# Attention masks added on VectorE with the score maximum, whole-array head outputs, and a new load and instruction order

**Profile.** How to read it: one execution, slowest core, us unless ns; L and a number is a source line. 1 busy time by engine, 2 the same in 40 slices (tenths; PEclk the granted TensorE clock), 3 DMA queues, 4 the chain that set the end, 5 groups by cost and what they waited for, 6 DMA issues and landing times.

```text
span 259.9 us, 6288 instructions; the slowest of 8 cores (257.7 to 259.9 us)
## 1 busy us (share of the span) xinstructions
PE 240.3 (92%) x2442; PEld 179.8 (69%) x2442; DVE 180.1 (69%) x400; ACT 179.4 (69%) x558; POOL 149.5 (58%) x160
## 2 busy tenths in 40 slices
PE   0299999999999999999998999999999999999991
PEld 0178745997565588855796776678775597898881
DVE  2419145867798978998896456987565987544685
ACT  1016865460968947998678998588998698897440
POOL 4350650365436998859978323998621998743222
PEclk9999999999999999999999999999999999999999
DMA  6992000000000000013011000030200001300011
GB/s 110 350 318 79 1 3 3 5 0 0 3 0 3 0 4 3 4 31 70 11 24 30 4 0 3 0 74 9 45 0 3 0 3 29 76 4 10 13 40 40
DMA packets 7733, 9.11 MB, mean 35 GB/s; under 512 B 3736, under 2 KB 5400, under 8 KB 7576
## 3 DMA queue, kind: packets, MB, share of 16 engines
q1 hardware_dynamic: 6984, 7.79, 11.4%
q10 hardware_dynamic: 720, 0.93, 1.0%
HBM read 5.57 MB, written 0.52 MB: 23 GB/s over the span
## 4 chain that ended last, share of the span: by engine, by line
PE 77%; ACT 14%; DVE 4%; DMA 3%; issue 1%; ACTq 0%; POOLq 0%; POOL 0%; DVEq 0%
PE bank L614 14%; PE bank L604 8%; ACT work L1048 7%; PE bank L509 6%; PE bank L521 6%; PE bank L624 4%; PE bank L646 4%; PE bank L656 4%; PE bank L576 3%; PE bank L550 3%; DMA x_in<-x 3%; PE bank L668 3%; PE bank L690 3%; PE bank L679 2%; PE bank L680 2%; ACT L1073 2%
## 5 line engine op out<-in xcount | busy, mean ns | idle before, releaser
L906 POOL TENSOR_TENSOR rotr<-prod 128x1024 f32<-128x1024 f32 x16 | 37.9, 2367 | 22.5 <-DVE prod L1251 21.3
L1048 ACT ACTIVATE work<-bank,nbias 128x128 f32<-128x128 f32 x128 | 45.6, 387 | 4.6 <-DVE nbias L1266 4.6
L614 PE MATMUL bank<-wqkv_sb,work 128*128 128x512 f32 x96 | 46.3, 607 | 0.5 <-ACT work L1017 0.4
L1251 DVE TENSOR_TENSOR prod<-bank,rot 128x1024 f32<-128x1024 f32 x32 | 38.5, 1213 | 8.2 <-ACT sqr L1025 7.4
L922 POOL TENSOR_TENSOR work<-work,rden 128x1024 f32<-128x1024 f32 x16 | 30.3, 1897 | 15.6 <-DVE rden L1278 15.6
L916 POOL TENSOR_TENSOR rotr<-rotr,rs 128x1024 f32<-128x1024 f32 x16 | 30.4, 1902 | 6.1 <-ACT rs L1032 5.1
L1048 ACT ACTIVATION_READ_ACCUMULATOR work<-bank,nbias 128x1 f32 x128 | 29.1, 228 | 0.0
L1266 DVE TENSOR_REDUCE nbias<-bank 128x4 f32<-128x512 f32 x32 | 21.3, 680 | 9.3 <-PE bank L646 9.2
L614 PEld LDWEIGHTS bank<-wqkv_sb,work 128*128 128x128 f32 x96 | 16.5, 189 | 15.1 <-issue 13.2
L1025 ACT ACTIVATE sqr<-bank 128x512 f32<-128x512 f32 x32 | 19.0, 605 | 6.3 <-PE bank L614 6.1
L869 POOL TENSOR_SCALAR veps<-stats 128x2 f32<-128x2 f32 x24 | 4.6, 193 | 31.2 <-DVE stats L1128 30.9
(11 more groups left out here) (139 smaller groups left out, 578.2 us busy)
## 6 DMA issues: line engine op xcount, KB each, us to landing
work<-v SPq DMA_DIRECT2D x16, 128.0 KB, 2.3
wqkv_sb<-wqkv_in SPq DMA_DIRECT2D x1, 1536.0 KB, 11.0
w_sb<-w_in SPq DMA_DIRECT2D x1, 684.0 KB, 13.2
mw<-mlstm_w_in SPq DMA_DIRECT2D x2, 256.0 KB, 8.2
mw<-mlstm_w_in ACTq DMA_DIRECT2D x2, 256.0 KB, 8.9
wo_sb<-wo_in SPq DMA_DIRECT2D x1, 512.0 KB, 12.2
out<-stream SPq DMA_DIRECT2D x8, 64.0 KB, 1.6
stream<-stream SPq DMA_DIRECT2D x8, 56.0 KB, 2.1
```

What stands on the lines that cost most here:

```text
L614: T.matmul(use.tile[:, :], sT[b][:, t * P:(t + 1) * P], wqkv_sb[:, l - 1, w * HD:(w + 1) * HD], start=True, stop=True))
L906: g.tensor_tensor(rotr[j][:, :, :, :].rearrange("p w h (u e) -> p (w h) u e", u=2), first, second, ALU.add)\
L1048: ins = A.activation(probs[b][t][:, h, :], use.tile[:, j * P:(j + 1) * P], ACT.Exp, bias=nbias[b][:, t, h:h + 1], accum_out=rsum[b][:, t, ...
L1251: V.tensor_tensor(prod[j][:, :, w, :, :], src, tab, ALU.mult).then_inc(use.free, 1)
```

**Old kernel.**

| what | value |
|---|---|
| TensorE busy, share of the span | 240.3 us, 92% |
| VectorE busy | 180.1 us, 69% |
| ScalarE busy | 179.4 us, 69% |
| GpSimd busy | 149.5 us, 58% |
| TensorE's first matmul starts | 11.03 us |
| TensorE busy from 11.00 to 254.50 us | 240.3 of 243.5 us |
| score maximum on VectorE, 128x512, 32 times | 21.3 us, 680 ns each |
| granted TensorE clock | 0.993 to 0.999 on all cores |

**Computes.**

```python
# mLSTM, per head, over time t (the kernel uses its matrix form, with decays as weights)
C = f * C + i * outer(v, k);  n = f * n + i * k
h = (C @ q) / max(abs(n @ q), 1) * sigmoid(o);  x = x + norm(h) @ W_out.T

# each of 2 layers, windows of 64 tokens; a window sees itself and the window before it
q, k, v = split(shift_token(x) @ wqkv);  q, k = rotary_xpos(l2norm(q), l2norm(k))
sim  = einsum('bhwid,bhwjd->bhwij', q * 8, k)         # 64 rows x 128 columns
mask = (i < j) | (i > j + WINDOW) | (j == -1)
attn = softmax(where(mask, -max, sim));  out = einsum('bhwij,bhwjd->bhwid', attn, v)
x = x + out @ wo;  a, g = split(norm(shift_token(x)) @ w1 + b1);  x = x + (a * gelu(g)) @ w2 + b2
```

**Patch.** In the attention scores, TensorE no longer writes the mask into the bank; every score matmul now covers 128 columns and starts its own sum. VectorE reads each head's 128x128 scores with the mask tile, adds them, multiplies by -1, takes the minimum into the bias, and writes the negated masked scores to SBUF, where ScalarE takes its exponential with a scale of -1 in place. The bank is freed by VectorE instead of ScalarE. In the mLSTM head outputs, one matmul with 128 weight columns takes the place of two with 64. The loads of x and of the mLSTM weights are given out anew over the two load queues. GpSimd no longer makes the bfloat16 identity. The table of slots and the string of banks are new; of the table, only the lines on the start and on one head output are shown.

```diff
--- before.py
+++ after.py
@@ -63,120 +63,120 @@
...
-        "x_stats": (None, None, (  4,   0,   2,   1), (  3,   1,   4,   2), None),
-        "heads_k": (( 10,   1,  41,   7), None, ( 12,  11,  33,  10), None, None),
-        "x_norm": (None, None, (  6,   3,   7,   5), None, None),
...
+        "x_stats": (None, None, (  1,   0,   2,   4), (  2,   1,   3,   4), None),
+        "heads_k": ((  8,   1,  36,  10), None, ( 10,  12,  30,  11), None, None),
+        "x_norm": (None, None, (  5,   3,   6,   7), None, None),
...
-        "heads_out0": (( 25,  27,  78,  58), None, ( 22,  20,  60,  46), None, None),
...
+        "heads_out0": (( 26,  27,  82,  51), None, ( 19,  23,  65,  40), None, None),
...
@@ -283,7 +283,6 @@
 
 
         ident = sb("ident", [P, P])
-        ident_bf = sb("ident_bf", [P, P], BF16)
         first_band = sb("first_band", [P, P], BF16)
         band = sb("band", [P, P], BF16)
         sel = sb("sel", [SPLIT * GR, GR], BF16)
@@ -404,7 +403,7 @@
         ss_ready = counts("sums_of_squares_ready")
         norms_ready = counts("inverse_norms_ready")
         rot_ready = counts("rotated_ready")
-        max_ready = counts("score_max_ready")
+        sums_ready = counts("row_sums_ready")
         inv_ready = counts("inverse_sums_ready")
         probs_ready = counts("probabilities_ready")
         gelu_ready = counts("gelu_ready")
@@ -572,16 +571,10 @@
                     use = claim((b, l, f"heads_out{2 * t + g2}"))
                     for j in range(4):
                         h = 4 * g2 + j
-                        for a in (0, WINDOW):
-                            last = T.matmul(use.tile[a:a + WINDOW, j * (D + 1):(j + 1) * (D + 1)],
-                                            weights[b][:, h, t * P + a:t * P + a + WINDOW], v[b][:, 0, h, :],
-                                            start=True, stop=t == 0)
-                        if t == 0:
-                            continue
-                        for a in (0, WINDOW):
-                            last = T.matmul(use.tile[a:a + WINDOW, j * (D + 1):(j + 1) * (D + 1)],
-                                            weights[b][:, h, SEQ + a:SEQ + a + WINDOW], v[b][:, 1, h, :],
-                                            start=False, stop=True)
+                        o = use.tile[:, j * (D + 1):(j + 1) * (D + 1)]
+                        last = T.matmul(o, weights[b][:, h, t * P:(t + 1) * P], v[b][:, 0, h, :], start=True, stop=t == 0)
+                        if t == 1:
+                            last = T.matmul(o, weights[b][:, h, SEQ:DW], v[b][:, 1, h, :], start=False, stop=True)
                     full(use, to_dve, last)
 
                 def outputs_T(b, l, t):
@@ -625,26 +618,16 @@
                         full(use, to_act, last)
 
                 def attention_scores(b, l, t):
-
-
-                    once.wait(masks_ready, 1)
                     wait_evacuated(made[b, l, "rotated0"] + made[b, l, f"rotated{t}"])
                     uses = [claim((b, l, f"scores{2 * t + i}")) for i in range(2)]
                     outs = [use.tile[:, :].rearrange("p (h t) -> p h t", h=4) for use in uses]
-                    for i in range(2):
-                        rows = slice(i * D, (i + 1) * D)
-                        for a in (0, WINDOW):
-                            seen = first_band if t == 0 and a == 0 else band
-                            T.matmul(outs[i][a:a + WINDOW, :, :], ident_bf[rows, rows],
-                                     seen[rows, :].unsqueeze(1).broadcast_to([D, 4, P]), start=True, stop=False)
                     for j in range(4):
                         for i in range(2):
                             q, k = head_rows(qT[b], 2 * j + i), head_rows(kT[b], 2 * j + i)
                             for a in (0, WINDOW):
                                 at = 0 if t == 0 else WINDOW + a
-                                n = WINDOW if t == 0 and a == 0 else P
-                                last = T.matmul(outs[i][a:a + WINDOW, j, 0:n], q[:, t * P + a:t * P + a + WINDOW],
-                                                k[:, at:at + n], start=False, stop=j == 3)
+                                last = T.matmul(outs[i][a:a + WINDOW, j, :], q[:, t * P + a:t * P + a + WINDOW],
+                                                k[:, at:at + P], start=True, stop=True)
                             if j == 3:
                                 full(uses[i], to_dve, last)
 
@@ -752,9 +735,8 @@
 
             @block.sync
             def _(sp):
-                for b in (0, 2):
-                    sp.dma_start(x_in[b][:, :, :], xv[b]).then_inc(x_loaded[b].sem, 16)
-                for j in (1, 2):
+                sp.dma_start(x_in[0][:, :, :], xv[0]).then_inc(x_loaded[0].sem, 16)
+                for j in (1, 0, 2):
                     sp.dma_start(mw[:, j, :], mlstm_w[:, j, :]).then_inc(mw_loaded[j], 16)
                 sp.dma_start(bias_n[:, :], bias_rows).then_inc(bias_loaded, 16)
                 sp.dma_start(w_out_raw, w_out_in).then_inc(raw_loaded, 16)
@@ -831,21 +813,19 @@
                     ins.then_inc(sel_ready, 1)
 
                 def masks(b, l):
-                    g.tensor_copy(ident_bf[:, :], ident[:, :])
                     link(g.memset(first_band[:, :], 0.0))
                     link(g.memset(band[:, :], 0.0))
 
                     half = first_band[0:WINDOW, :]
                     link(g.affine_select(out=half, in_=half, compare_op=ALU.is_ge, fill=MASKED,
                                          base=0, pattern=[[-1, P]], channel_multiplier=1))
-                    link(g.tensor_copy(first_band[WINDOW:P, :], half))
-
                     half = band[0:WINDOW, :]
                     link(g.affine_select(out=half, in_=half, compare_op=ALU.is_ge, fill=MASKED,
                                          base=WINDOW, pattern=[[-1, P]], channel_multiplier=1))
                     link(g.affine_select(out=half, in_=half, compare_op=ALU.is_ge, fill=MASKED,
                                          base=0, pattern=[[1, P]], channel_multiplier=-1))
                     link(g.tensor_copy(band[WINDOW:P, :], half))
+                    link(g.tensor_copy(first_band[WINDOW:P, :], half))
                     pool.sem_inc(masks_ready, 1)
 
                 def scale_weights(b, l):
@@ -1043,12 +1023,12 @@
 
                 def softmax(b, l, t, i):
                     use = made[b, l, f"scores{2 * t + i}"][0]
-                    act.wait_ge(max_ready[b].sem, max_ready[b].next())
+                    act.wait_ge(use.free, use.value)
                     for j, h in enumerate(heads_of(i)):
-                        ins = A.activation(probs[b][t][:, h, :], use.tile[:, j * P:(j + 1) * P], ACT.Exp,
-                                           bias=nbias[b][:, t, h:h + 1],
+                        part = probs[b][t][:, h, :]
+                        ins = A.activation(part, part, ACT.Exp, bias=nbias[b][:, t, h:h + 1], scale=-1.0,
                                            accum_out=rsum[b][:, t, h:h + 1])
-                    ins.then_inc(use.free, 1)
+                    ins.then_inc(sums_ready[b].sem, 1)
 
                 def probs_T(b, l, k):
                     use = made[b, l, f"probs{k}"][0]
@@ -1061,11 +1041,10 @@
                     A.activation(gel[b][0:m, k, :], wait_full(use)[0:m, 0:SEQ], ACT.Gelu,
                                  bias=b1_c[0:m, 2 * (l - 1) + 1, k:k + 1]).then_inc(gelu_ready[b].sem, 1)
 
-                act.dma_start(x_in[1][:, :, :], xv[1]).then_inc(x_loaded[1].sem, 16)
+                for b in (1, 2, 3):
+                    act.dma_start(x_in[b][:, :, :], xv[b]).then_inc(x_loaded[b].sem, 16)
                 act.dma_start(cols[:, :], small).then_inc(gates_loaded, 16)
-                act.dma_start(x_in[3][:, :, :], xv[3]).then_inc(x_loaded[3].sem, 16)
-                for j in (0, 3):
-                    act.dma_start(mw[:, j, :], mlstm_w[:, j, :]).then_inc(mw_loaded[j], 16)
+                act.dma_start(mw[:, 3, :], mlstm_w[:, 3, :]).then_inc(mw_loaded[3], 16)
 
                 def load_table(later):
                     if not FUNCTIONS.get(later[0], set()) <= TABLES[tables[-1]]:
@@ -1260,11 +1239,15 @@
                     V.tensor_reduce(rs[b][:, t, :, :].rearrange("p w h -> p (w h)"), ss[b][:, t, :, :], axis=AXX, op=ALU.max)\
                      .then_inc(ss_ready[b].sem, 1)
 
-                def score_max(b, l, t, i):
-
+                def masked_max(b, l, t, i):
                     use = made[b, l, f"scores{2 * t + i}"][0]
-                    V.tensor_reduce(nbias[b][:, t, i:H:2], wait_full(use)[:, :].rearrange("p (h t) -> p h t", h=4),
-                                    axis=AXX, op=ALU.max, negate=True).then_inc(max_ready[b].sem, 1)
+                    tile = wait_full(use)
+                    once.wait(masks_ready, 1)
+                    mask = first_band if t == 0 else band
+                    for j, h in enumerate(heads_of(i)):
```

(93 more changed lines are left out.)

**Outcome.** The edit cost 1.3% of the run time.

The changed kernel takes 266.03 us (median; 265.76 to 266.28) where the kernel before took 262.85 us in the same job: ratio 1.0133, 95% interval 1.0117 to 1.0149. The profiled execution's slowest core spans 264.4 us, 4.5 us more than before. All times and ratios here are of undisturbed executions: one of the four of the last kernel under Experiments took 300.3 us, with the cores of one die at a lower granted clock (0.85 on the slowest), and is left out.

What follows compares the result with a forecast made beforehand. The prediction took TensorE's work, plus any new wait, to set the time: 262.8 - 3.8 + 8.5 + 1.5 - 2 = 267.0 us, taken as 266.5, range 257.5 to 270.5.

Steps and rivals of the forecast that it cites:

- Head outputs: mLSTM head outputs: 192 matmuls with 128 weight columns cost about 20.5 us where 384 cost about 12: plus 8.5 us.
- Masks off TensorE: Attention scores: 64 mask matmuls removed, sixteen groups of four at 0.24 us each, worth 3.8 us.
- New waits of TensorE: TensorE waits from VectorE's added work, softened by banks freed before ScalarE's exponential: put at 1.5 us.
- VectorE's price: Masked maxima on VectorE: 32 of 680 ns become 128 instructions at 342 ns, 21 us become about 43.
- Earlier start: First transpose, waiting on VectorE's statistics of two later x blocks: x blocks nearer the queue heads bring 2 us.
- The sign: Whole kernel: slower by over 0.2%, chance 0.61; faster by over 0.2% had 0.34, within 0.2% had 0.05.

Runs made afterwards that it cites:

- the last kernel under Experiments: Changed kernel with each whole-array head matmul streaming 128 columns in place of 65, the extra ones unread: 265.78 us (median of three), ratio 1.0143.

**Why the prediction was right.**

The main cause of the measured outcome is the whole-array head outputs. Put back to two matmuls of 64 weight columns each, they alone bring the changed kernel from 266.0 to 258.1 us, which is 4.3 us faster than the kernel before; put alone into the kernel before, they cost 8.65 us. Everything else in the change together is a gain.

- **Head outputs, forecast +8.5 us.** Right in size (8.9 us by the distances between starts), and the reason stands as far as it was tested. The forecast said that a load of 128 float32 weight columns cannot hide behind 65 streamed columns, while the two column halves load side by side. Measured, 192 such matmuls stand 0.111 us apart and take 21.3 us, where 384 half-width ones, 0.03 us apart, took 12.4 us. With 128 columns streamed in place of 65 the distance stayed 0.11 us and the time 265.8 us, so the streaming does not set it. That the load does is inferred. Its recorded length does not show it: a load of 128 columns is recorded with 192 ns here, with 141 ns in the transposes, and one of 64 columns with 137 ns, all longer than the distances. By the Trainium skill (TensorE: Matmul & The Clock Gate, section "LDWEIGHTS (loading the stationary operand)") a load takes its column count divided by 1.2 in nanoseconds; for 128 columns that is an estimate of 107 ns, and the measured distance of 111 ns agrees. The Trainium skill (TensorEngine Tiling (Array Packing), section "Key Properties") says that different tiles of the array can load and multiply in parallel; the 0.03 us between half-width matmuls agree.
- **Masks off TensorE, forecast -3.8 us.** Too large. The 0.24 us from each group of four mask matmuls to the first score matmul are gone, but the whole stage shrank only from 1.22 us (171.52 to 172.74 before, shown below) to 1.03 us (221.69 to 222.72 after), as the score matmuls themselves take about 0.05 us longer. All stages together gained 2.8 us.
- **New waits of TensorE, forecast +1.5 us.** Too small. Idle time after the first matmul rose by 2.2 us, from 2.9 to 5.1; the longest single new wait is 1.0 us for GpSimd's scaling of the probabilities.
- **VectorE's price, forecast about 43 us.** Too large. The masked minima are 39.5 us by their rows, but tile instruction and accumulator read overlap: a pair starts every 0.21 us, which is 27 us for 128, against 21.3 us before. VectorE's busy time rose by 6.6 us, from 180.1 to 186.7, and it did not become the bound.
- **Earlier start, forecast -2 us.** Too large for the core that counts. On the slowest core the x block that VectorE waited for landed 0.5 us sooner, and the first transpose started 0.8 us sooner (10.23 instead of 11.03 us). Over the eight cores the median start fell by 2.1 us, from 10.3 to 8.3, but the starts lie between 6.6 and 10.2 us (8.9 to 11.3 before), and the time is that of the slowest core.

**What the forecast left out.** Matmuls that the change does not touch take 3.0 us less by the distances between starts. A stretch of the kernel before:

```profile
168.66 1.04 PE L624 MATMUL bank<-ident,rotr 128*128 128x128 f32 x8
169.53 1.04 PE L656 MATMUL bank<-ident,work 128*128 128x128 f32 x8
170.50 1.09 PE L668 MATMUL bank<-qT,v 128*64 128x128 f32 x16
171.52 0.40 PE L638 MATMUL bank<-first_band,ident_bf 64*64 64x512 bf16 x1
...
171.76 1.04 PE L646 MATMUL bank<-kT,qT 64*64 64x64 f32 x32
172.74 0.44 PE L624 MATMUL bank<-ident,rotr 128*128 128x128 f32 x2
```

Eight transposes take 0.87 us (168.66 to 169.53) when the next matmul uses the same part of the array, and 0.97 us (169.53 to 170.50) when it uses a 128x64 one, so this change of tile costs about 0.1 us. The kernel before has 98 such changes and the changed kernel 70, leaving out those to or from a tile with 85 or 86 rows or columns in the MLP, where many cost nothing (112 ns to the next start with or without). The time of the untouched matmuls goes with this count: 208.8 us with 98 changes, 207.9 with 89 (whole-array head outputs alone, in the old order), 206.0 with 77 (the changed kernel with its head outputs put back) and 205.8 with 70. With the masks moved and the old order kept, the count stays at 98 and the time does not fall (209.9 us, a few of its matmuls at half clock). No run changed the order alone, so this share is well supported but not isolated.

The terms missed by +0.4 (head outputs), +1.0 (masks), +0.7 (waits), +1.2 (start) and -3.0 us (what was left out), which nearly cancel, so the closeness of the total, 266.5 against 266.0, is partly luck. The forecast's own sum was 267.0 us and was lowered by 0.5 without a reason. The sign rested on the one large term, and that one was right.

A dependence on the order was also unforeseen. With the old order, banks and loads, the moved masks made the kernel 5.4 us slower (267.8 us): TensorE idled 6.2 us more, and in the longest of these waits VectorE came late to a normalisation, and its two instructions of 0.34 us took 4.18 us beside two of GpSimd, so that TensorE idled for 2.9 us and then, on the slowest core, had half its clock for 3.4 us. With the new order, banks and loads, and half-width head outputs, the same masks are in a kernel of 258.1 us. How much of its gain of 4.3 us on the kernel before is owed to the masks and how much to the order, no run separates.

**What to carry to other kernels.**

When few columns are streamed per load, two matmuls on the two column halves, which load side by side, can beat one on the whole array, here 0.06 us against 0.111 us for the same work. Read such costs from the distance between starts, since neither the busy time of a group nor the recorded length of its loads (192 ns here, at a distance of 111 ns) shows how closely its matmuls follow each other. When work moves from the full engine to another one, the old order of instructions may no longer fit (here it went with 6.2 us more idle time), and a change made of several parts should be timed part by part: this one held a gain of 4.3 us under a loss of 7.8.

**What the runs showed of the hardware.**

- 192 matmuls with 128 float32 weight columns stand 0.11 us apart whether 65 or 128 columns are streamed; 384 with 64 weight columns on alternating column halves stand 0.03 us apart.
- Two VectorE instructions from SBUF to SBUF with a normal length of 0.34 us took 2.2 and 2.1 us while GpSimd instructions on SBUF ran, and each ended right after one (138.72 after 138.63 us, 140.69 after 140.61). The Trainium skill (SBUF — State Buffer, section "SBUF: two separate sides") says that the two engines share a pair of ports, which a GpSimd instruction or a VectorE instruction in a two-port mode holds for its whole length while the other waits; the ends in the trace agree, though the second VectorE instruction is recorded as starting 0.07 us before the GpSimd one, and no run here took the GpSimd instructions away.
- VectorE's add-and-minimum on 128x128 (283 ns) and its accumulator read (83 ns) overlap, one pair every 0.21 us. On ScalarE the exponential from SBUF lasts 394 ns against 387 from PSUM, and its accumulator read 193 ns against 228.
- In the kernel with the moved masks in the old order, after 2.9 us of idle TensorE the granted clock stood at half for 3.4 us on three cores and for 6.8 us on a fourth. The other four cores idled for the same 2.9 us at this place and stayed at full clock.
- A change from a 128x128 tile of the array to a smaller one of 64 rows or columns added about 0.1 us to the distance between matmuls (112 to 202 and more in the transposes).
